# Attention on one core: VectorE's program written out tile by tile, and the closing of a group of four tiles cut into halves over three tiles

## The chip, the core and the metric

The kernel runs on one core of a Trainium2 chip. The metric is the device time of one execution in microseconds, less is better. One core has five engines that run programs of their own and meet at semaphores: TensorE (PE, with its weight loads shown as PEld), VectorE (DVE), ScalarE (ACT), GpSimd (POOL) and SyncE (SP), which in this kernel issues nearly all DMAs.

## The reference, cut to what matters

The program is four layers, run one after the other on x of shape (2, 2048, 512): a transformer block with an attention bias, an adapter, a rotation, and a small feed-forward choice. The change touches the attention of the first layer alone. For each of 2 batches and 16 heads (head size 32) with 2048 queries and keys:

```
scores  = q @ k.T / sqrt(32) + attention_bias[b, h]     # bias: 2 x 16 x 2048 x 2048 float32
scores  = where(mask, -1e30, scores)
probs   = softmax(scores, axis=-1)
context = probs @ v
```

The bias is 537 MB and is read once from memory. It sets the traffic of this stage.

## The kernel before

The four layers are four phases with a barrier between them; attention runs from about 400 to 2840 us of the span. Its unit is a **tile**: 128 queries of one head against all 2048 keys, 16 tiles to a head (q = 0 to 15), 512 tiles in all (t). A tile has four **chunks** of 512 keys (c = 0 to 3), so there are 2048 chunks. Four tiles are a **group** (U = 4, 128 groups): their contexts lie side by side in one PSUM bank, `o_bank[g % 2]`. Eight tiles are an octet (RING = 8 bias buffers).

How one chunk runs:

- SP loads the bias tile t + 8 into `scores` as soon as tile t has been transposed (L625).
- POOL adds a mask to the last 128 columns of each chunk of the bias tile, five tiles ahead (L667, `add_mask`).
- PE writes q times k into one of two banks `s_bank` (L838) and adds the mask of the other 384 columns (L846). The L838 of a chunk waits until VectorE is done with the chunk two before (`scored`), since there are two banks.
- VectorE adds the bias and takes the minimum (L687, `score`). After the four chunks of a tile it makes the row's shift (L692, `row_shift`).
- ACT takes the exponential (L753). PE transposes (L835, L840) seven chunks behind the scores, and ACT copies the result out of PSUM (L760).
- The rest of each probability below bfloat16 is computed by VectorE for c = 0 (L698, `split`) and by POOL for c = 1 to 3 (L676, `b_low`).
- PE multiplies by v twelve chunks behind the scores: L826 with the top part, L827 with the rest. The L826 of c = 1 to 3 waits for POOL's L676.
- When the four tiles of group g are summed up, VectorE **closes** the group: reciprocal of the row sums (L705), scaling (L707), sum of three parts (L714). PE waits with the first product of group g + 2 until group g is scaled (`o_scaled`).
- SP stores the closed group (L617, `store`), and at q = 1 of each head loads q, k and v of the next head: nine DMAs (L592 to L594, `load_head`).

PE runs a program that is written out; in each step it does a transposed block, one L838, three more transposes, eight products with v, one L846. POOL's program is written out too. VectorE's is a loop over octets (`octet`): the first octet is written out, the other 63 are one hardware loop, whose waits compare with registers. `wait_apart` is a wait followed by a semaphore increment as an instruction of its own. SP and ACT keep their loops.

In VectorE's loop the closing of group g stands in tile 4g + 7: reciprocal and scaling between the third and the fourth `score`, the sum behind `row_shift`, just ahead of the next tile. That is tile 3 of an octet for one group and tile 7, the last before the loop turns, for the next.

Of the kernel before, what the change touches and what calls it, by code (L numbers as in the profile page):

```python
# [8 lines left out]
ALU = mybir.AluOpType  # L9
ACT = mybir.ActivationFunctionType  # L10
AX = mybir.AxisListType
# [8 lines left out]
P = 128  # L20
# [3 lines left out]
HD = D // H  # L24
HV = HD + 1
VP = 3 * HV
# [41 lines left out]
def wait(engine, sem, value):  # L68

    if not isinstance(value, int) or value > 0:  # L70
        engine.wait_ge(sem, value)
# [12 lines left out]
def wait_apart(engine, sem, value, gate):  # L84


    engine.wait_ge(sem, value)
    engine.sem_inc(gate, 1)
# [421 lines left out]
U = 4  # L510
RING = 2 * U
# [12 lines left out]
def attention_phase(nc, sp_gate, S, B, io, q2_dram, k2_dram, v_dram, mask8_dram, mask_add_dram, ctx_dram):  # L524
# [7 lines left out]
    NCK = S // BANK  # L532
    NB = BANK // P
    NG = NQ // U
    TILES = B * H * NQ
    GROUPS = TILES // U
    PER_HEAD = NQ * NCK
    PAIR = B * PER_HEAD
# [9 lines left out]
    with ExitStack() as ctx:  # L548
# [18 lines left out]
        denom = sb("b_denom", [P, U, 1])  # L567
        scaled = sb("b_scaled", [P, U, 3, HD])
        ctx_out = [sb(f"b_ctx_out{i}", [P, U, HD]) for i in range(2)]
# [33 lines left out]
        @block.sync  # L603
        def _(sp):
            load_head(sp, 0, 0, 0)
            load_mask(sp, 0, 0, 1, first_mask)
            for w in range(U):
                sp.dma_start(scores[w][:, :], bias_tiles[w]).then_inc(bias_loaded[w], 16)
            load_mask(sp, 0, 1, U, group_mask[0])
            for w in range(U, RING):  # L610
                sp.dma_start(scores[w][:, :], bias_tiles[w]).then_inc(bias_loaded[w], 16)
            for g in range(1, NG):
                load_mask(sp, 0, g * U, (g + 1) * U, group_mask[g])

            def store(g, par):
                wait_apart(sp, ctx_ready, g + 1, sp_gate)
                sp.dma_start(ctx_dram[g], ctx_out[par].rearrange("p u d -> p (u d)")).then_inc(ctx_stored[par], 16)  # L617

            def head(b, h, side, first=False, last=False, batch_ends=False):

                hd = b * H + h
                for q in range(NQ):
                    if not last or q + RING < NQ:
                        wait_apart(sp, transposed, (hd * NQ + q + 1) * NCK, sp_gate)
                        sp.dma_start(scores[q % RING][:, :], bias_tiles[hd * NQ + q + RING]  # L625
                                     ).then_inc(bias_loaded[q % RING], 16)
                    if q == 1 and not last:

                        if not first:
                            wait_apart(sp, pv_done, hd * PER_HEAD, sp_gate)  # L630
                        load_head(sp, *((b + 1, 0) if batch_ends else (b, h + 1)), 1 - side)
                    if batch_ends and q % U == U - 1:
                        wait_apart(sp, masked, hd * NQ + q + 1, sp_gate)
                        load_mask(sp, b + 1, q + 1 - U, q + 1, group_mask[q // U])
                    if q % U == U - 1 and not (first and q == U - 1):
                        store(hd * NG + (q // U - 1), (q // U + 1) % 2)

            for b in range(B):
                head(b, 0, 0, first=b == 0)
                head(b, 1, 1)  # L640
                with sp.Fori(1, H // 2 - 1) as pair:
                    for side in range(2):
                        head(b, pair * 2 + side, side)
                head(b, H - 2, 0)
                head(b, H - 1, 1, last=b == B - 1, batch_ends=b < B - 1)
            store(GROUPS - 1, (GROUPS - 1) % 2)
            for par in range(2):
                sp.wait_ge(ctx_stored[par], (GROUPS // 2) * 16)

# [29 lines left out]
        @block.vector  # L679
        def _(dve):  # L680

            def score(t, w, c):
                cols = slice(c * BANK, (c + 1) * BANK)
                if c == 0:
                    dve.wait_ge(masked, t + 1)
                wait_apart(dve, qk_done, t * NCK + c + 1, dve_gate)
                dve.tensor_tensor_reduce(scores[w][:, cols], s_bank[c % SB][:, :], scores[w][:, cols], -1.0, 3.0e38,  # L687
                                         ALU.add, ALU.min, chunk_min[w % 2][:, c:c + 1]).then_inc(scored, 1)

            def row_shift(t, w):  # L690
                dve.wait_ge(scored, (t + 1) * NCK)
                dve.tensor_scalar(lifted[w % 2][:, :], chunk_min[w % 2][:, :], LIFT, None, ALU.add, ALU.min,  # L692
                                  accum_out=shift[w][:, :]).then_inc(shift_ready, 1)

            def split(t, w):

                dve.wait_ge(copied, t * NCK + 1)
                dve.tensor_tensor(low[w % 2][:, 0, :], t_bank[0][:, :], top[w % 2][:, 0, :], ALU.subtract  # L698
                                  ).then_inc(dve_low, 1)

            def scale_group(g, par):

                parts = o_bank[par][:, 0:U * VP].rearrange("p (u t v) -> p u t v", u=U, t=3)
                dve.wait_ge(pv_done, (g + 1) * (U * NCK))
                dve.reciprocal(denom[:, :, :], parts[:, :, 0, HD:HV]).then_inc(inverted, 1)  # L705
                dve.wait_ge(inverted, g + 1)
                dve.tensor_tensor(scaled[:, :, :, :], parts[:, :, :, 0:HD],  # L707
                                  denom[:, :, :].unsqueeze(3).to_broadcast([P, U, 3, HD]), ALU.mult
                                  ).then_inc(o_scaled, 1)

            def sum_group(g, par, stores):
                wait(dve, ctx_stored[par], stores)
                dve.wait_ge(o_scaled, g + 1)
                dve.tensor_reduce(ctx_out[par][:, :, :], scaled.rearrange("p u t d -> p u d t"), AX.X, ALU.add  # L714
                                  ).then_inc(ctx_ready, 1)

            def octet(o, first):


                for w in range(RING):  # L720
                    t = o * RING + w
                    g, par = o * 2 + (w // U - 1), (w // U + 1) % 2
                    closes = w % U == U - 1 and not (first and w < U)
                    dve.wait_ge(bias_loaded[w], o * 16 + 16)
                    score(t, w, 0)
                    score(t, w, 1)
                    if not (first and w < 2):
                        split(t - 2, (w - 2) % RING)
                    score(t, w, 2)
                    if closes:  # L730
                        scale_group(g, par)
                    score(t, w, 3)
                    row_shift(t, w)
                    if closes:
                        sum_group(g, par, (o - 1 if w < U else o) * 16)

            octet(0, True)
            with dve.Fori(1, TILES // RING) as o:
                octet(o, False)
            split(TILES - 2, RING - 2)  # L740
            split(TILES - 1, RING - 1)
            last = GROUPS - 1
            scale_group(last, last % 2)
            sum_group(last, last % 2, (GROUPS // 2 - 1) * 16)

        @block.scalar
        def _(act):
# [34 lines left out]
        def _(pe):  # L782
# [28 lines left out]
            def contexts(h, i):  # L811

                r = i - PV_LAG
                t, c = r // NCK, r % NCK
                side, u, par = r // PER_HEAD % 2, t % U, t % 2
                out = o_bank[t // U % 2][:, u * VP:(u + 1) * VP]
                if u == 0 and c == 0 and (not isinstance(h, int) or h * PAIR + r >= 2 * U * NCK):
                    pe.wait_ge(o_scaled, h * (PAIR // (U * NCK)) + (t // U - 1))
                if c == 0:
                    pe.wait_ge(dve_low, h * (PAIR // NCK) + (t + 1))  # L820
                else:
                    pe.wait_ge(pool_low, h * (PAIR // NCK * (NCK - 1)) + (t * (NCK - 1) + c))
                for k in range(NB):
                    keys = slice(k * P, (k + 1) * P)
                    block_v = vh[side][:, c * NB + k, :]
                    pe.matmul(out, top[par][:, c, keys], block_v, start=(c == 0 and k == 0), stop=False)  # L826
                    last = pe.matmul(out[:, 0:2 * HV], low[par][:, c, keys], block_v[:, 0:2 * HV], start=False,  # L827
                                     stop=(c == NCK - 1 and k == NB - 1))
                last.then_inc(pv_done, 1)
# [952 lines left out]
```

## Time and profile before

| | |
|---|---|
| median of 3 runs | 4652.44 us (4648.49 to 4656.04) |
| the profiled execution | 4648.42 us |
| its span, first to last instruction | 4646.6 us |
| mean granted TensorE clock | 0.976 |
| PE, PEld busy | 4346.2 us (94%), 3242.7 us (70%) |
| DVE, ACT, POOL busy | 2729.6 us (59%), 2688.2 us (58%), 2614.8 us (56%) |
| bytes over DMA | 794.14 MB, mean 171 GB/s over the span |

The profile is of one execution, and the sums below are made against its 4648.42 us. Busy times are unions of the instructions' times; matmuls overlap one another, so a busy PE is not PE at its peak. Shares of the whole span mix four phases; the attention phase has to be looked at by itself.

### The profile page before, as it was taken

Reading aid. Unit: us, or ns where it says so; the run is one execution under the profiler, and the core shown is the slowest. Engines: PE = TensorE matmul, PEld = TensorE weight load, DVE = VectorE, ACT = ScalarE, POOL = GpSimd, SP = SyncE. Lnnn points to the kernel's source line nnn. Section 1 sums busy time; section 2 is a strip of 40 time slices with the busy share of each in tenths; the row PEclk is TensorE's granted clock in tenths of the full one; section 3 lists DMA queues with packets and bytes.
Section 4 is the critical chain, followed back from the end, with each engine's and each line's share of the span. In section 5 each row is a group of like instructions: output and inputs, shape, how many; then the busy total and the mean of one; then the engine's idle time right before and its main releaser. Section 6 shows DMA issues by size and latency. Waiting matters only on the chain. (4 is left out here: it accounts for less than half of the span.)

```text
span 4646.6 us, 100317 instructions
## 1 busy us (share of the span) xinstructions
PE 4346.2 (94%) x34769; PEld 3242.7 (70%) x34769; DVE 2729.6 (59%) x7249; ACT 2688.2 (58%) x3823; POOL 2614.8 (56%) x2388
## 2 busy tenths in 40 slices
PE   7886999999999999999999996999999996999998
PEld 6665888888888888888888885555555552444443
DVE  5654778777777777777777775122222214554453
ACT  4444989999999989989999995111111111222221
POOL 6564989888888989888988885000000001222220
PEclk9998999999999999999999998999999997999999
DMA  5779787877777887878787875011111003000000
GB/s 206 249 233 310 251 266 247 271 252 266 251 270 258 297 275 253 269 248 271 247 272 251 266 252 162 18 27 27 27 27 27 9 10 141 19 27 18 27 18 18
DMA packets 266978, 794.14 MB, mean 171 GB/s; under 512 B 85920, under 2 KB 135600, under 8 KB 191280
## 3 DMA queue, kind: packets, MB, share of 16 engines
q1 hardware_dynamic: 265520, 776.55, 50.2%
q10 hardware_dynamic: 1152, 12.98, 0.7%
q8 instruction: 257, 4.21, 0.4%
q14 instruction: 49, 0.40, 0.0%
HBM read 698.87 MB, written 90.58 MB: 170 GB/s over the span
## 5 line engine op out<-in xcount | busy, mean ns | idle before, releaser
L687 DVE CUSTOM_DVE_ANT_0 b_scores<-b_s_bank,b_scores 128x512 f32<-128x512 f32 x2048 | 1404.8, 688 | 524.1 <-PE b_s_bank L846 451.0
L676 POOL TENSOR_TENSOR b_low<-b_probs 128x512 f16<-128x512 f32 x1536 | 1573.6, 1042 | 152.3 <-ACT b_probs L760 117.5
L760 ACT ACTIVATE b_probs<-b_t_bank 128x512 f32<-128x512 f32 x2048 | 1214.8, 594 | 253.0 <-PE b_t_bank L840 183.3
L753 ACT ACTIVATE b_scores<-b_scores,b_shift 128x1024 f32<-128x1024 f32 x1024 | 1169.3, 1142 | 20.3 <-DVE b_lifted L692 20.3
L838 PE MATMUL b_s_bank<-b_kst,b_qst 128*128 128x512 f32 x2046 | 994.3, 486 | 27.5 <-DVE b_chunk_min L687 19.5
L840 PE MATMUL b_t_bank<-b_ident,b_scores 128*128 128x128 f32 x6144 | 1003.3, 272 | 0.0
L826 PE MATMUL b_o_bank<-b_vh,b_probs 128*128 128x99 bf16 x8192 | 890.9, 208 | 11.7 <-POOL b_low L676 11.7
L840 PEld LDWEIGHTS b_t_bank<-b_ident,b_scores 128*128 128x128 f32 x6144 | 796.4, 140 | 144.3 <-issue 0.5
L827 PE MATMUL b_o_bank<-b_vh,b_low 128*128 128x66 bf16 x8192 | 862.8, 193 | 0.0
L826 PEld LDWEIGHTS b_o_bank<-b_vh,b_probs 128*128 128x128 bf16 x8192 | 711.5, 97 | 14.6 <-POOL b_low L676 14.4
L667 POOL TENSOR_TENSOR b_scores<-b_scores,b_mask_add 128x512 f32<-128x512 f32 x512 | 597.3, 1167 | 162.4 <-DMA b_scores<-in_fside 141.7
L827 PEld LDWEIGHTS b_o_bank<-b_vh,b_low 128*128 128x128 f16 x8192 | 665.1, 98 | 23.0
L846 PE MATMUL b_s_bank<-b_mask,b_mask_diag 128*128 128x384 fp8e4 x2046 | 670.3, 328 | 0.0
L835 PE MATMUL b_t_bank<-b_ident,b_scores 128*128 128x128 f32 x2048 | 559.0, 273 | 0.0
L1029 POOL TENSOR_TENSOR c_x1b<-c_x,c_b_row 128x512 f32<-128x512 f32 x32 | 43.7, 1393 | 818.5 <-DMA x<-c_x1b 803.2
L838 PEld LDWEIGHTS b_s_bank<-b_kst,b_qst 128*128 128x128 f32 x2046 | 387.4, 189 | 144.9 <-DVE b_chunk_min L687 76.7
L1135 PE MATMUL c_y_bank<-c_w,c_ff 128*128 128x512 f32 x1024 | 440.9, 592 | 1.6 <-DVE c_ff L1072 1.6
L1165 PE MATMUL c_f_bank<-c_hT,c_w 128*128 128x512 f32 x1536 | 366.4, 402 | 20.3 <-ACT c_hT L1101 20.3
L1135 PEld LDWEIGHTS c_y_bank<-c_w,c_ff 128*128 128x128 f32 x1024 | 194.5, 190 | 246.4 <-issue 244.4
L1165 PEld LDWEIGHTS c_f_bank<-c_hT,c_w 128*128 128x128 f32 x1536 | 299.2, 195 | 86.1 <-issue 14.0
L698 DVE TENSOR_TENSOR b_low<-b_t_bank,b_probs 128x512 f16<-128x512 f32 x512 | 351.1, 686 | 3.8 <-ACT b_probs L760 3.8
L835 PEld LDWEIGHTS b_t_bank<-b_ident,b_scores 128*128 128x128 f32 x2048 | 289.7, 141 | 0.2
(204 smaller groups left out, 4253.3 us busy)
## 6 DMA issues: line engine op xcount, KB each, us to landing
b_scores<-in_fside SPq DMA_DIRECT2D x512, 1024.0 KB, 5.2
b_qst<-q SPq DMA_DIRECT2D x128, 256.0 KB, 8.2
b_kst<-k SPq DMA_DIRECT2D x128, 256.0 KB, 8.7
q<-a_parts SPq DMA_DIRECT2D x32, 512.0 KB, 5.0
k<-a_parts SPq DMA_DIRECT2D x32, 512.0 KB, 9.8
v<-a_v_out ACTq DMA_DIRECT2D x8, 1584.0 KB, 5.2
b_vh<-v SPq DMA_DIRECT2D x32, 396.0 KB, 12.7
a_x_in<-in_x SPq DMA_DIRECT2D x8, 1024.0 KB, 6.1
```

Of the source, the lines that this page charges most:

```text
L676: pool.tensor_tensor(low[t % 2][:, c, :], probs[t % 2][:, c, :], top[t % 2][:, c, :], ALU.subtract).then_inc(pool_low, 1)
L687: dve.tensor_tensor_reduce(scores[w][:, cols], s_bank[c % SB][:, :], scores[w][:, cols], -1.0, 3.0e38, ALU.add, ALU.min, chunk_min[w % 2][ ...
L753: act.activation(scores[w][:, cols], scores[w][:, cols], ACT.Exp, bias=shift[w][:, 0:1], scale=-1.0).then_inc(exp_done, 1)
L760: act.activation(probs[w % 2][:, c, :], t_bank[c][:, :], ACT.Copy).then_inc(copied, 1)
L826: pe.matmul(out, top[par][:, c, keys], block_v, start=(c == 0 and k == 0), stop=False)
L827: last = pe.matmul(out[:, 0:2 * HV], low[par][:, c, keys], block_v[:, 0:2 * HV], start=False, stop=(c == NCK - 1 and k == NB - 1))
L835: pe.transpose(out, source, ident[:, :])
L838: pe.matmul(s_out[:, :], q_in, k_in, start=True, stop=False)
L840: last_turn = pe.transpose(out, source, ident[:, :])
L846: pe.matmul(s_out[:, 0:BY_PE], mask_diag[:, :], m_in, start=False, stop=True).then_inc(qk_done, 1)
L1135: last = pe.matmul(y_bank[s][:, :], ff[:, k, s * P:(s + 1) * P], w2[:, k, :], start=(k == 0), stop=(k == KF - 1))
L1165: out = pe.matmul(f_bank[f % 2][:, :], w1[:, wp, k, f * P:(f + 1) * P], hT[:, hp, k, :], start=(i == 0), stop=(i == len(passes) - 1))
```

## The change

VectorE's loop over octets is gone: its program is written out for all 512 tiles, with constants in its waits. The closing of a group is cut up and begins in the same place, but ends later. The reciprocal stays in tile 4g + 7, behind the third `score`. The scaling moves to tile 4g + 8, in two halves of two tiles each: one behind the first `score`, one behind the third. The sum moves to tile 4g + 9, in two halves at the same places. `o_scaled` and `ctx_ready` now count two to a group, and the waits on them are doubled. SP stores a group two tiles later (at q = 1, 5, 9, 13 instead of 3, 7, 11, 15). No other engine's program is moved.

```diff
-                    if q % U == U - 1 and not (first and q == U - 1):
-                        store(hd * NG + (q // U - 1), (q // U + 1) % 2)
+                    if q % U == 1 and not (first and q < 2 * U):
+                        store(hd * NG + (q // U - 2), q // U % 2)
...
+            def invert_group(g):
                 dve.wait_ge(pv_done, (g + 1) * (U * NCK))
-                dve.reciprocal(denom[:, :, :], parts[:, :, 0, HD:HV]).then_inc(inverted, 1)
+                dve.reciprocal(denom[:, :, :], group_parts(g)[:, :, 0, HD:HV]).then_inc(inverted, 1)
+
+            def scale_half(g, half):
+                us = slice(half * (U // 2), (half + 1) * (U // 2))
                 dve.wait_ge(inverted, g + 1)
-                dve.tensor_tensor(scaled[:, :, :, :], parts[:, :, :, 0:HD],
-                                  denom[:, :, :].unsqueeze(3).to_broadcast([P, U, 3, HD]), ALU.mult
+                dve.tensor_tensor(scaled[:, us, :, :], group_parts(g)[:, us, :, 0:HD],
+                                  denom[:, us, :].unsqueeze(3).to_broadcast([P, U // 2, 3, HD]), ALU.mult
                                   ).then_inc(o_scaled, 1)
...
+            def sum_half(g, half):
+                us = slice(half * (U // 2), (half + 1) * (U // 2))
+                if g >= 2 and half == 0:
+                    dve.wait_ge(ctx_stored[g % 2], g // 2 * 16)
+                dve.wait_ge(o_scaled, g * 2 + half + 1)
+                dve.tensor_reduce(ctx_out[g % 2][:, us, :], scaled[:, us, :, :].rearrange("p u t d -> p u d t"), AX.X,
+                                  ALU.add).then_inc(ctx_ready, 1)
+
+            for t in range(TILES):
+                w = t % RING
+                dve.wait_ge(bias_loaded[w], (t // RING + 1) * 16)
+                score(t, w, 0)
+                g = t // U - 2
+                if t % U == 0 and g >= 0:
+                    scale_half(g, 0)
+                if t % U == 1 and g >= 0:
+                    sum_half(g, 0)
+                score(t, w, 1)
+                if t >= 2:
+                    split(t - 2, (w - 2) % RING)
+                score(t, w, 2)
+                if t % U == U - 1 and t >= U:
+                    invert_group(t // U - 1)
+                if t % U == 0 and g >= 0:
+                    scale_half(g, 1)
+                if t % U == 1 and g >= 0:
+                    sum_half(g, 1)
+                score(t, w, 3)
+                row_shift(t, w)
```

Rows of the two programs show where things stand. Numbers of buffers are left out; in the changed kernel L687 has become L688, L692 L693, L698 L699, L705 L707, L707 L712 and L714 L721.

VectorE before, the last tile of the loop's body, from the reciprocal to the turn of the loop (the next instruction is the first `score` of the next octet):

```order
L705 RECIPROCAL b_denom<-b_o_bank 128x4 [waits b_pv_done]
L707 TENSOR_TENSOR b_scaled<-b_o_bank,b_denom 128x384 [waits b_inverted]
L87 REGISTER_ALU
L687 ISA b_scores,b_chunk_min<-b_s_bank,b_scores 128x512 [waits b_qk_done]
L687 ISA b_chunk_min 128x1
L691 REGISTER_ALU
L692 TENSOR_SCALAR b_lifted,b_shift<-b_chunk_min 128x4 [waits b_scored]
L714 TENSOR_REDUCE b_ctx_out<-b_scaled 128x128 [waits b_o_scaled,b_ctx_stored0]
L738 REGISTER_ALU
L738 COMPARE_AND_BRANCH
```

VectorE in the changed kernel, the tile behind the one with the reciprocal, from its first to its fourth `score`:

```order
L688 ISA b_scores,b_chunk_min<-b_s_bank,b_scores 128x512 [waits b_qk_done,b_bias_loaded4,b_masked]
L688 ISA b_chunk_min 128x1
L712 TENSOR_TENSOR b_scaled<-b_o_bank,b_denom 128x192 [waits b_inverted]
L688 ISA b_scores,b_chunk_min<-b_s_bank,b_scores 128x512 [waits b_qk_done]
L688 ISA b_chunk_min 128x1
L699 TENSOR_TENSOR b_low<-b_t_bank,b_probs 128x512 [waits b_copied]
L688 ISA b_scores,b_chunk_min<-b_s_bank,b_scores 128x512 [waits b_qk_done]
L688 ISA b_chunk_min 128x1
L712 TENSOR_TENSOR b_scaled<-b_o_bank,b_denom 128x192 [waits b_inverted]
L688 ISA b_scores,b_chunk_min<-b_s_bank,b_scores 128x512 [waits b_qk_done]
```

The scaling has left the tile of the reciprocal, and each half has a `score` ahead of it and one behind it; the sum stands the same way in the tile after that, and the branch is gone.

SP, from the last DMA of a head's load to the end of that head, as the difference of the two programs (`-` before, `+` changed; L625 loads a bias tile, L617 stores a group):

```order
 L594 DMA b_vh<-v 128x4x396
-L625 DMA b_scores<-in_fside 128x2048 [waits b_transposed] x2
-L617 DMA context<-b_ctx_out 128x128 [waits b_ctx_ready]
-L625 DMA b_scores<-in_fside 128x2048 [waits b_transposed] x4
-L617 DMA context<-b_ctx_out 128x128 [waits b_ctx_ready]
-L625 DMA b_scores<-in_fside 128x2048 [waits b_transposed] x4
-L617 DMA context<-b_ctx_out 128x128 [waits b_ctx_ready]
-L625 DMA b_scores<-in_fside 128x2048 [waits b_transposed] x4
-L617 DMA context<-b_ctx_out 128x128 [waits b_ctx_ready]
+L617 DMA context<-b_ctx_out 128x128 [waits b_ctx_ready]
+L625 DMA b_scores<-in_fside 128x2048 [waits b_transposed] x4
```

One store of each head has moved from behind two bias tiles to directly behind the head's load, ahead of the bias tile that SP loads at q = 2.

## Rows read from the trace of the kernel before

**Rows 1.** 1000 to 1500 us: busy PE, PEld, DVE, ACT, POOL; clock, DMA share, GB/s.

```profile
1000.00:1500.00 500.00, 495.66 (x5937) 436.69 (x5936) 397.35 (x1246) 451.19 (x637) 443.86 (x425) 1.00 0.77 258
```

**Rows 2.** Groups by line, 500 to 2800 us: busy us, mean ns | idle before.

```profile
L687 DVE CUSTOM_DVE_ANT_0 b_scores<-b_s_bank,b_scores 128x512 f32<-128x512 f32 x1948 | 1336.1, 688 | 451.1 <-PE b_s_bank L846 420.3 <-issue 14.8 <-POOL b_scores L667 1.6
...
L838 PE MATMUL b_s_bank<-b_kst,b_qst 128*128 128x512 f32 x1947 | 943.4, 485 | 17.7 <-DVE b_chunk_min L687 16.0
...
L838 PEld LDWEIGHTS b_s_bank<-b_kst,b_qst 128*128 128x128 f32 x1947 | 367.5, 189 | 128.1 <-DVE b_chunk_min L687 69.6
```

**Rows 3.** Timeline of PE, eight L838: start us, us, engine, line, operation.

```profile
1394.64 0.47 PE L838 MATMUL b_s_bank<-b_kst,b_qst 128*128 128x512 f32 x1
...
1468.81 0.48 PE L838 MATMUL b_s_bank<-b_kst,b_qst 128*128 128x512 f32 x1
...
1470.05 0.47 PE L838 MATMUL b_s_bank<-b_kst,b_qst 128*128 128x512 f32 x1
...
1488.93 0.50 PE L838 MATMUL b_s_bank<-b_kst,b_qst 128*128 128x512 f32 x1
...
1512.91 0.48 PE L838 MATMUL b_s_bank<-b_kst,b_qst 128*128 128x512 f32 x1
...
1514.05 0.48 PE L838 MATMUL b_s_bank<-b_kst,b_qst 128*128 128x512 f32 x1
...
1523.20 0.48 PE L838 MATMUL b_s_bank<-b_kst,b_qst 128*128 128x512 f32 x1
...
1545.45 0.47 PE L838 MATMUL b_s_bank<-b_kst,b_qst 128*128 128x512 f32 x1
```

**Rows 4.** Timeline of DVE, a closing in tile 3 of an octet.

```profile
1526.70 0.56 DVE L707 TENSOR_TENSOR b_scaled<-b_o_bank,b_denom 128x384 f32<-128x384 f32 x1
...
1528.09 0.60 DVE L714 TENSOR_REDUCE b_ctx_out<-b_scaled 128x128 f32<-128x384 f32 x1
1528.60 0.68 DVE L687 CUSTOM_DVE_ANT_0 b_scores<-b_s_bank,b_scores 128x512 f32<-128x512 f32 x1
```

**Rows 5.** Timeline of DVE, the first score behind the loop's turn.

```profile
1509.86 0.69 DVE L687 CUSTOM_DVE_ANT_0 b_scores<-b_s_bank,b_scores 128x512 f32<-128x512 f32 x1 [0.24 <-issue]
```

**Rows 6.** Timeline of DVE, second to fourth score of a tile without closing.

```profile
1515.51 0.69 DVE L687 CUSTOM_DVE_ANT_0 b_scores<-b_s_bank,b_scores 128x512 f32<-128x512 f32 x1 [0.43 <-PE b_s_bank L846]
...
1516.73 0.68 DVE L687 CUSTOM_DVE_ANT_0 b_scores<-b_s_bank,b_scores 128x512 f32<-128x512 f32 x1
...
1517.78 0.69 DVE L687 CUSTOM_DVE_ANT_0 b_scores<-b_s_bank,b_scores 128x512 f32<-128x512 f32 x1 [0.37 <-PE b_s_bank L846]
```

**Rows 7.** Timeline of SP: last DMA of a head's load, the next bias tiles.

```profile
1494.26 0.43 SPq L594 DMA_DIRECT2D b_vh<-v  x1
1494.84 4.91 SPq L625 DMA_DIRECT2D b_scores<-in_fside  x2
```

**Rows 8.** Timelines of POOL and PE, where that bias tile is awaited.

```profile
1509.59 1.15 POOL L667 TENSOR_TENSOR b_scores<-b_scores,b_mask_add 128x512 f32<-128x512 f32 x1 [3.50 <-DMA b_scores<-in_fside]
1510.70 3.04 POOL L676 TENSOR_TENSOR b_low<-b_probs 128x512 f16<-128x512 f32 x3
...
1512.42 0.21 PE L826 MATMUL b_o_bank<-b_vh,b_probs 128*128 128x99 bf16 x1
```

**Rows 9.** The same place in the second and in the last but one head.

```profile
527.30 2.04 POOL L676 TENSOR_TENSOR b_low<-b_probs 128x512 f16<-128x512 f32 x2
...
528.73 0.21 PE L826 MATMUL b_o_bank<-b_vh,b_probs 128*128 128x99 bf16 x1
...
2720.34 2.03 POOL L676 TENSOR_TENSOR b_low<-b_probs 128x512 f16<-128x512 f32 x2
...
2721.43 0.22 PE L826 MATMUL b_o_bank<-b_vh,b_probs 128*128 128x99 bf16 x1 [0.18 <-POOL b_low L676]
```

**Rows 10.** DMA by queue and issue, 500 to 2500 us.

```profile
DMA packets 105272, 526.94 MB, mean 263 GB/s; under 512 B 12480, under 2 KB 43968, under 8 KB 43968
...
context<-b_ctx_out SPq DMA_DIRECT2D x105, 64.0 KB, 5.5
```

More of the change, by code:

```diff
@@ L615, in store @@
             def store(g, par):
-                wait_apart(sp, ctx_ready, g + 1, sp_gate)
+                wait_apart(sp, ctx_ready, g * 2 + 2, sp_gate)
                 sp.dma_start(ctx_dram[g], ctx_out[par].rearrange("p u d -> p (u d)")).then_inc(ctx_stored[par], 16)
@@ L645, in _ @@
                 head(b, H - 1, 1, last=b == B - 1, batch_ends=b < B - 1)
-            store(GROUPS - 1, (GROUPS - 1) % 2)
+            for g in range(GROUPS - 2, GROUPS):
+                store(g, g % 2)
             for par in range(2):
@@ L699, in split, with group_parts @@
                                   ).then_inc(dve_low, 1)
-            def scale_group(g, par):
-                parts = o_bank[par][:, 0:U * VP].rearrange("p (u t v) -> p u t v", u=U, t=3)
+            def group_parts(g):
+                return o_bank[g % 2][:, 0:U * VP].rearrange("p (u t v) -> p u t v", u=U, t=3)
+            def invert_group(g):
                 dve.wait_ge(pv_done, (g + 1) * (U * NCK))
-                dve.reciprocal(denom[:, :, :], parts[:, :, 0, HD:HV]).then_inc(inverted, 1)
+                dve.reciprocal(denom[:, :, :], group_parts(g)[:, :, 0, HD:HV]).then_inc(inverted, 1)
@@ L709, in scale_group @@
                                   ).then_inc(o_scaled, 1)
[L711 to L735, printed above, removed]
@@ L737, in _ @@
-            octet(0, True)
-            with dve.Fori(1, TILES // RING) as o:
-                octet(o, False)
+            def sum_half(g, half):
[5 more added lines that the diff above has]
+                                  ALU.add).then_inc(ctx_ready, 1)
@@ L740, in _ @@
             split(TILES - 2, RING - 2)
             split(TILES - 1, RING - 1)
-            last = GROUPS - 1
-            scale_group(last, last % 2)
-            sum_group(last, last % 2, (GROUPS // 2 - 1) * 16)
+            for g in range(GROUPS - 2, GROUPS):
+                if g == GROUPS - 1:
+                    invert_group(g)
+                for half in range(2):
+                    scale_half(g, half)
+                for half in range(2):
+                    sum_half(g, half)
         @block.scalar
@@ L817, in contexts @@
                 if u == 0 and c == 0 and (not isinstance(h, int) or h * PAIR + r >= 2 * U * NCK):
-                    pe.wait_ge(o_scaled, h * (PAIR // (U * NCK)) + (t // U - 1))
+                    pe.wait_ge(o_scaled, (h * (PAIR // (U * NCK)) + (t // U - 1)) * 2)
                 if c == 0:
```

## The prediction

> **What bounds the kernel now.** I began with the busy times in a stretch of attention: TensorE (PE) is busy 495.66 of 500 us at a granted clock of 1.00, ACT comes next with 451, POOL with 444, VectorE with 397 [rows 1]. So PE sets the pace, and an edit is worth what it takes out of PE's program or makes PE wait. The groups by line say who makes it wait: the L838 of a chunk stands 69.6 us (its weight load) and 16.0 us (the matmul) for VectorE's `score`, while VectorE stands 420.3 us for PE [rows 2]. VectorE has time on the whole and lacks it at some places.
>
> Waits of matmuls understate this, since a held matmul also stretches what lies around it. The distance between L838, one per chunk, does not. Two tiles without closing take 1514.05 to 1523.20, 9.15 us, so 4.58 a tile. Two whole heads take 1394.64 to 1545.45, so 75.40 a head [rows 3]. Sixteen plain tiles are 73.28; the first chunk of a head takes 1.24 (1468.81 to 1470.05) where a quarter of a plain tile is 1.15, 0.09 more, whatever VectorE does. That is 73.37, and the four closings of a head cost PE 75.40 - 73.37 = 2.03 us.
>
> What is to be seen at a closing: scaling 0.56 and sum 0.60 lie in one tile, and the next `score` starts 0.51 behind the start of the sum [rows 4]. At the loop's turn 0.24 us come on top in which VectorE waits for nothing that the profile shows ("issue") [rows 5].
>
> **The change, part by part.**
>
> *The halves.* A half has 192 elements a partition; no row shows one. Above it is bounded by the whole: it pushes the next `score` by 0.51 us. Below by nothing. Between: a 512-wide L687 takes 0.69 and the 384-wide L707 0.56 [rows 2, 4], 1.0 ns an element, so a half is 0.19 shorter: 0.37 for scaling, 0.41 for the sum. Of the whole sum 0.60 - 0.51 = 0.09 lay under the next instruction, so a half pushes by 0.28 or 0.32. Where it lands, VectorE idles: 0.43 us ahead of the second `score` of a plain tile, 0.37 ahead of the fourth [rows 6]. All four halves fit, so I cost them at nothing. Their cover is that idle time. If it were gone, the third `score` (which starts without idle time behind `split`) would be late next, and behind it the L838 two chunks on, so PE. The reciprocal stays in its place, now alone in a 0.37 gap.
>
> At the upper bound, 0.51 in gaps of 0.43 and 0.37, two tiles of each group would lose about 0.1 us: 128 x 2 x 0.1 = 26 us.
>
> The Trainium skill ("VectorE: DVE Perf Modes", section "The TRN2 errata") speaks against halves: a VectorE instruction pays a fixed latency, so it advises tiles of 512 elements and more. Its formula for a float32 `tensor_tensor`, (N + 151)/0.96 ns, gives 0.56 us for 384, as the row has it, and 0.36 for 192. By it the closings keep VectorE busy about 0.4 us longer a group, some 50 us in all, which would count only if VectorE set the pace; as the rows stand it does not, and the sum is the same by both.
>
> *The loop's turn.* Its 0.24 us goes, 63 times; it is part of the 2.03. A longer program has to be brought in; PE's and POOL's are written out already, and no L838 waits for anything but VectorE [rows 2]. I cost it at nothing. The Trainium skill ("Runtime: NRT & Kernel Launch", section "Instruction fetch mechanics") has straight code streamed ahead and a taken branch breaking that; the 0.24 agrees.
>
> *Waits.* `o_scaled` comes in tile 4g + 8 instead of 4g + 7; PE wants it twelve chunks behind the scores of tile 4g + 8, near tile 4g + 11. `ctx_ready` comes in tile 4g + 9; SP asks for it when that tile is transposed, seven chunks on. Neither can hold anyone. ACT at 451/500 of a 4.71 us tile is 4.25, POOL with one L667 and three L676 back to back 1510.70 + 3.04 - 1509.59 = 4.15 [rows 8]; both fit in 4.58.
>
> *So PE runs every tile in 4.58:* 32 heads x 2.03 = 65 us off.
>
> *What a faster PE runs into.* In 31 of the 32 heads SP loads the next head at q = 1, its last DMA at 1494.26, and the bias tile of q = 2 at 1494.84 [rows 7]. POOL starts on that tile at 1509.59 after idling 3.50 for the DMA, 14.75 us after the issue; it is the queue working off the head's load, so landing hangs on when that load was issued. Then L667 and one L676, done at 1510.70 + 1.04 = 1511.74, and PE takes the result at 1512.42 [rows 8]: 0.68 us to spare. Where PE waits there, as in the last but one head, it starts 0.05 to 0.06 behind the L676 (2720.34 + 1.04, then 2721.43). In the second head the distance is 0.39 (527.30 + 1.04, then 528.73) [rows 9]. Over the 30 heads from the second to that one it lies between 0.06 and 0.99, mean 0.30: a spare of only 0.24 us.
>
> Between the L838 at 1488.93, ahead of the head's load, and that at 1512.91, behind this product, lie 20 chunks with two closings: 23.98 us, where five plain tiles are 22.90 [rows 3]. The load is issued when tile q = 1 is transposed, ahead of both closings, so PE arrives 1.08 us earlier at a result that does not. Besides, the store of a group now stands in SP's queue between the load and that bias tile: 64 KB at the mean 263 GB/s is 0.25 us [rows 10]. Bounds: nothing, and 4.0 us if 128 rows cost what the bias tile's 128 rows do (1 MB at 263 GB/s). I take 0.25: 16 bias tiles and a head's load are some 19 MB, which fill the 0.77 DMA share of 75.40 us at 335 GB/s and leave a store no microseconds [rows 1]. SP's own time for the store costs nothing, as the queue is far behind.
>
> PE then waits 1.08 + 0.25 - 0.24 = 1.09 us a head longer than today: 31 x 1.09 = 34 us given back.
>
> *Sum:* 4648.4 (the profiled execution, 1.8 above its span) - 65 + 34 = 4617. The median of the runs shown is 4.0 above that execution; a median may again lie some us above, and I say 4618. A change within 0.2% (9 us) is what a measurement of this kernel can't tell from none.
>
> **The rivals.**
> - *The whole gain:* the transfer is no limit, PE's earlier arrival is absorbed: 4583. For it: most heads show no wait of PE there today. Against: spares of 0.24 us on the mean, and POOL's 3.50 idle ends with the DMA. 14 in 100; with part of it, 4583 to 4604.
> - *The closings still hold PE:* halves near the upper bound, or VectorE's written-out program waits for its code about as long as at the loop's turns: 4617 + 26 = 4643, hardly a change. Against: gaps of 0.37 and 0.43, and PE's and POOL's programs. 11 in 100.
> - *Slower, by the store:* each us by which it delays the bias tile behind a head's load costs 31 us. From 0.25 + 1.0 us on nothing is gained; at half of the bound, 2.0 us, the time is 4617 + 31 x 1.75 = 4671. For it: it is short rows of 512 bytes in the one queue at its fullest moment. Against: the DMA share above. 9 in 100.
> - *As forecast:* 66 in 100, 4605 to 4632.
>
> **How the numbers follow.** From 4590 to 4645 lie the forecast, about a third of the first rival and most of the second: 8 in 10. Faster by over 0.2%: the forecast and the first rival, 0.80; within: the second, 0.11; slower: the third, 0.09.
>
> **What would show it.** Scaling 128x192 near 0.37 us and sum near 0.41; no "issue" ahead of `score`; the wait of L838 for `score` nearly gone from its 85.6 us; 4.58 us over any tile but the one behind a head's load; a wait of PE for POOL's L676 once in nearly every head, about 1 us; the bias tile's landing a quarter of a us later against the load's issue. I am wrong if L838 still waits at the closings, or if PE meets no wait behind the load, or if that wait is several us.

## The result, and the profile after

The changed kernel takes 4636.67 us, median of 6 runs (4631.13 to 4641.44), against 4650.47 us (4643.01 to 4658.12) for the kernel before in the same rounds. The ratio is 0.9971, with an interval of 0.9961 to 0.9981: some 13.5 us less, where 32 were forecast. It went the forecast way, by less than half, and past 4632, where the forecast's own range ended; the wider range, 4590 to 4645, still holds it.

The profiled execution took 4631.13 us with a span of 4629.3, so 17.3 less than the one before. Who waits for whom between 500 and 2750 us (engine, tile and line, releaser: us in total, times, longest us):

```profile
POOL b_scores L668 <- DMA b_scores<-in_fside: 134.6, 31, 6.3
...
PEld b_o_bank L835 <- POOL b_low L677: 31.7, 30, 2.9
PE b_o_bank L835 <- POOL b_low L677: 24.6, 27, 2.7
...
PEld b_s_bank L847 <- DVE b_chunk_min L688: 6.2, 16, 0.5
DVE b_scores L688 <- issue: 1.3, 4, 0.4
PE b_s_bank L847 <- DVE b_chunk_min L688: 1.3, 8, 0.2
```

The wait of L847 (L838 before) for VectorE's score, 69.6 and 16.0 us in [rows 2], is down to 6.2 and 1.3, and the "issue" ahead of the score, 14.8, to 1.3. In their place PE waits for POOL's L677 in nearly every head, 27 times and 24.6 us. The closing takes what was estimated, by the groups by line in the same window:

```profile
L721 DVE TENSOR_REDUCE b_ctx_out<-b_scaled 128x64 f32<-128x192 f32 x240 | 88.8, 370 | 0.0
L712 DVE TENSOR_TENSOR b_scaled<-b_o_bank,b_denom 128x192 f32<-128x192 f32 x240 | 84.8, 353 | 0.0
```

So the halves fit, and PE meets the wait behind the head's load. What doesn't fit is the plain tile. L847 at the two ends of two tiles with neither a load nor a reciprocal's tile between, and at the starts of the second and the last head (timeline of PE):

```profile
484.57 0.47 PE L847 MATMUL b_s_bank<-b_kst,b_qst 128*128 128x512 f32 x1
...
1509.51 0.48 PE L847 MATMUL b_s_bank<-b_kst,b_qst 128*128 128x512 f32 x1
...
1518.74 0.48 PE L847 MATMUL b_s_bank<-b_kst,b_qst 128*128 128x512 f32 x1
...
2735.87 0.47 PE L847 MATMUL b_s_bank<-b_kst,b_qst 128*128 128x512 f32 x1
```

Two tiles take 9.23 us, 4.615 each, where [rows 3] have 4.58 (4.578 unrounded, the median over all plain tiles). A head takes (2735.87 - 484.57)/30 = 75.04, so 0.57 less than the 75.61 of the same 30 heads before, (2754.48 - 486.29)/30:

```profile
486.29 0.47 PE L838 MATMUL b_s_bank<-b_kst,b_qst 128*128 128x512 f32 x1
...
2754.48 0.47 PE L838 MATMUL b_s_bank<-b_kst,b_qst 128*128 128x512 f32 x1
```

And the excess sits in one place of the tile. Timeline of VectorE, from the end of one tile into the next, and of PE the two L855 (L846 before) that the two scores wait for:

```profile
1509.43 0.16 DVE L693 TENSOR_SCALAR_CACHE_REDUCE b_lifted<-b_chunk_min 128x4 f32<-128x4 f32 x1
1509.51 0.08 DVE L693 DVE_READ_ACCUMULATOR b_lifted<-b_chunk_min 128x1 f32 x1
1509.94 0.69 DVE L688 CUSTOM_DVE_ANT_0 b_scores<-b_s_bank,b_scores 128x512 f32<-128x512 f32 x1 [0.34 <-PE b_s_bank L855]
...
1510.97 0.69 DVE L688 CUSTOM_DVE_ANT_0 b_scores<-b_s_bank,b_scores 128x512 f32<-128x512 f32 x1 [0.33 <-PE b_s_bank L855]
```

```profile
1509.32 0.33 PE L855 MATMUL b_s_bank<-b_mask,b_mask_diag 128*128 128x384 fp8e4 x1
...
1510.45 0.33 PE L855 MATMUL b_s_bank<-b_mask,b_mask_diag 128*128 128x384 fp8e4 x1
```

The first score of the tile starts 1509.94 - 1509.65 = 0.29 us behind the end of its L855, the second 1510.97 - 1510.78 = 0.19. In the kernel before the first score starts 0.19 behind too:

```profile
1514.37 0.69 DVE L687 CUSTOM_DVE_ANT_0 b_scores<-b_s_bank,b_scores 128x512 f32<-128x512 f32 x1 [0.23 <-PE b_s_bank L846]
```

```profile
1513.86 0.33 PE L846 MATMUL b_s_bank<-b_mask,b_mask_diag 128*128 128x384 fp8e4 x1
```

What VectorE's sequencer does in that time stands in the trace too (start us, ns, instruction, the semaphores it waits for and increments by number: 163 is `qk_done`, 150 `masked`, 154 and 155 `bias_loaded` of the tile's buffer, 175 the gate). The changed kernel:

```
1509.687 21  L87 EVENT_SEMAPHORE  $S[163]>=
1509.762 50  L88 EVENT_SEMAPHORE  $S[155]>= $S[150]>= $S[175]++
1509.939 692 L688 CUSTOM_DVE_ANT_0
```

and the kernel before:

```
1513.987 45  L685 ALU_OP  $S[154]>=
1514.080 40  L87 ALU_OP  $S[150]>=
1514.225 21  L88 EVENT_SEMAPHORE  $S[163]>= $S[175]++
1514.373 692 L687 CUSTOM_DVE_ANT_0
```

In the loop the waits for bias and mask ride on register instructions that run while PE is still at work; the wait for PE comes last. Written out with constants there are no such instructions. The three waits are packed into two semaphore instructions, and the wait for PE came first: the two that have long been met are carried out behind it, some 0.1 us late. By the median over all tiles, 294 ns against 189. Theory W says that this is the missing 18 us (512 x 0.035).

### The profile page after: what moved, and what is told of

The parts are those of the page before. It is cut to its first block and busy times, and to the rows that moved or that the text cites. A ratio compares the mean times of both kernels' runs of the same rounds, so it can differ in the third digit from the quotient of the medians.

```text
span 4629.3 us, 97547 instructions
## 1 busy us (share of the span) xinstructions
PE 4328.7 (94%) x34769; PEld 3246.9 (70%) x34769; DVE 2744.5 (59%) x7505; ACT 2682.1 (58%) x3823; POOL 2605.7 (56%) x2388
## 5 line engine op out<-in xcount | busy, mean ns | idle before, releaser
L688 DVE CUSTOM_DVE_ANT_0 b_scores<-b_s_bank,b_scores 128x512 f32<-128x512 f32 x2048 | 1410.9, 689 | 499.7 <-PE b_s_bank L855 415.5
L677 POOL TENSOR_TENSOR b_low<-b_probs 128x512 f16<-128x512 f32 x1536 | 1568.5, 1042 | 128.8 <-ACT b_probs L769 98.1
L847 PE MATMUL b_s_bank<-b_kst,b_qst 128*128 128x512 f32 x2046 | 992.6, 485 | 11.0 <-DMA b_mask_add<-mask_add 6.1
L835 PE MATMUL b_o_bank<-b_vh,b_probs 128*128 128x99 bf16 x8192 | 891.7, 208 | 31.1 <-POOL b_low L677 31.0
L835 PEld LDWEIGHTS b_o_bank<-b_vh,b_probs 128*128 128x128 bf16 x8192 | 711.2, 98 | 39.0 <-POOL b_low L677 39.0
L855 PE MATMUL b_s_bank<-b_mask,b_mask_diag 128*128 128x384 fp8e4 x2046 | 671.0, 328 | 0.0
L847 PEld LDWEIGHTS b_s_bank<-b_kst,b_qst 128*128 128x128 f32 x2046 | 388.2, 190 | 101.2 <-DVE b_chunk_min L688 11.6
L699 DVE TENSOR_TENSOR b_low<-b_t_bank,b_probs 128x512 f16<-128x512 f32 x512 | 351.3, 686 | 4.5 <-ACT b_probs L769 4.5
```

The source lines that it names most:

```text
L677: pool.tensor_tensor(low[t % 2][:, c, :], probs[t % 2][:, c, :], top[t % 2][:, c, :], ALU.subtract).then_inc(pool_low, 1)
L847: pe.matmul(s_out[:, :], q_in, k_in, start=True, stop=False)
L855: pe.matmul(s_out[:, 0:BY_PE], mask_diag[:, :], m_in, start=False, stop=True).then_inc(qk_done, 1)
```

## The experiments

Ratios are to the kernel before, run in the same rounds, with 95% intervals. Stalls "behind the load" are the time by which the step in question is longer than its neighbours, summed over 31 heads of the profiled execution: 6.5 us before, 30.2 changed.

**One redundant wait less.** VectorE's wait for the bias tile is implied by its wait for POOL's mask.

```diff
             for t in range(TILES):
                 w = t % RING
-                dve.wait_ge(bias_loaded[w], (t // RING + 1) * 16)
                 score(t, w, 0)
```

> The changed kernel, with VectorE's own wait for the bias tile left out (the wait for POOL's mask, which itself waits for the bias tile, stays and implies it). Theory W: in the written-out program the first score of a tile goes through a second semaphore instruction, with the waits for bias and mask, only after its wait for PE, so it starts 294 ns behind PE instead of 189, and a plain tile takes 4.614 us instead of 4.578. With one wait less the 294 should fall to some 190 to 220, a plain tile to about 4.58, L847 should no longer wait for the score, and of the 18 us some 6 should go back into the wait behind a head's load: about 4625. Rival H: the step is longer since the halves fill VectorE's gaps; then the 294 may move but the tile stays at 4.61 and the time at 4637.

Measured: 4625.77 us, ratio 0.9956 (0.9942 to 0.9969). The remaining two waits and the increment are one instruction, and the first score starts 176 ns behind PE (median). L846 (L838 before) two plain tiles apart (timeline of PE):

```profile
1509.21 0.48 PE L846 MATMUL b_s_bank<-b_kst,b_qst 128*128 128x512 f32 x1
...
1518.37 0.48 PE L846 MATMUL b_s_bank<-b_kst,b_qst 128*128 128x512 f32 x1
```

9.16 us, 4.58 a tile, with the halves in their places. The stall behind the load grew from 30.2 to 36.2 us: of 18 us, 6 went back, as expected. The halves, still there, are not what makes the tile longer, so Rival H is out.

**The same wait in another place.** To tell the place from the wait as such, all waits are kept:

```diff
-                dve.wait_ge(bias_loaded[w], (t // RING + 1) * 16)
+                if t == 0:
+                    dve.wait_ge(bias_loaded[0], 16)
                 score(t, w, 0)
...
                 score(t, w, 3)
+                if t + 1 < TILES:
+                    dve.wait_ge(bias_loaded[(t + 1) % RING], ((t + 1) // RING + 1) * 16)
                 row_shift(t, w)
```

> The changed kernel with every wait kept, but VectorE's wait for the next tile's bias put ahead of the row shift of the tile before, where it is met long since. Theory W (the first score is late since a second semaphore instruction with waits already met is carried out behind its wait for PE): first score near 189 ns as without that wait, plain tile 4.58 us, about 4626. Rival (the wait as such costs, wherever it stands): first score or row shift some 0.1 us late, plain tile 4.61, about 4637.

Measured: 4618.88 us, ratio 0.9942 (0.9928 to 0.9955). Two plain tiles (timeline of PE):

```profile
1503.83 0.48 PE L850 MATMUL b_s_bank<-b_kst,b_qst 128*128 128x512 f32 x1
...
1512.99 0.48 PE L850 MATMUL b_s_bank<-b_kst,b_qst 128*128 128x512 f32 x1
```

Again 9.16. The row shift pays instead, as its group shows (idle before it 65.2 us, 16.6 in the changed kernel), and that holds nobody:

```profile
L693 DVE TENSOR_SCALAR_CACHE_REDUCE b_lifted<-b_chunk_min 128x4 f32<-128x4 f32 x481 | 75.5, 157 | 65.2 <-DVE b_chunk_min L688 1.9
```

So it is where the wait stands. Why this run is 7 us faster than the one without the wait was not settled; their intervals overlap, and of the 5.1 us between the two profiled executions only 2.1 lie in the attention.

**Written out, closings left whole.** The kernel before with one line changed:

```diff
-            with dve.Fori(1, TILES // RING) as o:
+            for o in range(1, TILES // RING):
                 octet(o, False)
```

> The kernel before with nothing changed but VectorE's loop written out; the closings stay whole and in place. Theory W: the turn of the loop no longer adds its 0.24 us to two closings of a head (0.48 us a head less), but the 12 plain tiles of a head are 0.036 us longer (0.43 more): no change within 5 us of the kernel before, 294 ns at the first score of every tile. Rival (my forecast, that writing out costs nothing): 15 us less than before, first score at 189 ns. Rival F (code has to be fetched): slower than before, with waits of VectorE for nothing the profile shows.

Measured: 4640.34 us, ratio 0.9978 (0.9969 to 0.9987), 10 us less than before, between Theory W and the forecast's rival. The first score is at 293 ns (median) and a plain tile takes 4.61 us, as W says. Two plain tiles, 9.22 us (timeline of PE):

```profile
1564.90 0.48 PE L838 MATMUL b_s_bank<-b_kst,b_qst 128*128 128x512 f32 x1
...
1574.12 0.48 PE L838 MATMUL b_s_bank<-b_kst,b_qst 128*128 128x512 f32 x1
```

The tile behind a turn of the loop fell from 5.16 to 4.82 us, and the one behind the other closing, which I had taken as unchanged, from 5.01 to 4.86: a register instruction of the loop had lain there too, and with it the sum started 0.11 us behind the read of the row shift, where it now follows at once. Per head that is 2 x (0.34 + 0.15) less and 12 x 0.035 more, 0.56 us, 18 in all, of which about 7 went into the stall behind the load (13.2 us). Theory W's longer tile is there, without any halves; its time was missed, since my price of the loop was too low.

**Halves in the loop.** The changed kernel's closing, in the hardware loop of the kernel before:

```diff
+            octet(0, True)
+            octet(1, False)
+            with dve.Fori(2, TILES // RING) as o:
+                octet(o, False)
```

with `scale_half`, `sum_half` and `invert_group` called in `octet` at the places of the changed kernel.

> The halves laid over three tiles as in the changed kernel, but in VectorE's hardware loop over octets (the first two octets written out). Theory W: the first score stays at 189 ns, plain tiles at 4.578 us, the closings hide, and 31 us go (the 65 of the forecast less 34 behind the heads' loads): about 4619, ratio 0.9935, with longer waits for POOL behind the loads than in the changed kernel. The turn of the loop (0.24 us) now lies in VectorE's own gap ahead of a tile and costs at most 0.1 us, 60 times. Rival H: as the changed kernel, 4637, ratio 0.997.

Measured: 4629.46 us, ratio 0.9957 (0.9943 to 0.997), 10 us short of the expectation. The plain tile is as W says (timeline of PE, two tiles, 9.16 us):

```profile
1507.93 0.48 PE L854 MATMUL b_s_bank<-b_kst,b_qst 128*128 128x512 f32 x1
...
1517.09 0.48 PE L854 MATMUL b_s_bank<-b_kst,b_qst 128*128 128x512 f32 x1
```

The turn of the loop costs more than I gave it. Timeline of VectorE at one turn:

```profile
1497.87 0.08 DVE L693 DVE_READ_ACCUMULATOR b_lifted<-b_chunk_min 128x1 f32 x1
1498.63 0.69 DVE L688 CUSTOM_DVE_ANT_0 b_scores<-b_s_bank,b_scores 128x512 f32<-128x512 f32 x1 [0.68 <-PE b_s_bank L862]
```

The score starts 0.76 us behind the read, and 0.32 within an octet (1514.05 to 1514.37 in the kernel before). The profile lays the idle time to PE; the instructions of the turn lie in it. Of the two turns of a head one falls into the stall behind the load; behind the other (q = 0) the tile takes 4.84 us by the median, and 4.55 in the run with one wait less; for all turns that is an estimate of 0.29 x 62 = 18 us. Against that, some 26 us came back behind the loads (a stall of 32 us against 6.5) where 34 were expected; together that is the 10 us. So a turn costs more than the 0.24 us of [rows 5]; the closing had covered the rest. Whether the halves are better off outside the loop is not shown: 4629 lies between the 4637 of the changed kernel and the 4626 and 4619 of the two runs above, and the intervals overlap.

**The head's load laid over the head.** The changed kernel with

```diff
-                    if q == 1 and not last:
+                    if q in (1, 3, 5, 7, 9) and not last:
...
-                        if not first:
+                        if not first and q == 1:
                             wait_apart(sp, pv_done, hd * PER_HEAD, sp_gate)
-                        load_head(sp, *((b + 1, 0) if batch_ends else (b, h + 1)), 1 - side)
+                        load_head(sp, *((b + 1, 0) if batch_ends else (b, h + 1)), 1 - side, (q // 2,))
```

where the last argument picks one pair of q and k, or v.

> The changed kernel, with the next head's load laid over the head: one pair of q and k at q = 1, 3, 5 and 7, v at q = 9, instead of nine DMAs at q = 1. Theory G (give-back): the waits of PE for POOL behind the head's load, 30 us in all in the changed kernel, go away, POOL's wait for bias tiles too: 4637 - 30 = 4607, ratio 0.990. Rival: the queue is short on the whole and not at that place; then the wait is only spread and the time stays at 4637.

Measured: 4600.83 us, ratio 0.9895 (0.988 to 0.991). The waits, 500 to 2750 us:

```profile
POOL b_scores L671 <- DMA b_scores<-in_fside: 9.5, 7, 3.8
...
PEld b_o_bank L838 <- POOL b_low L680: 0.9, 1, 0.9
PE b_o_bank L838 <- POOL b_low L680: 0.6, 1, 0.6
```

POOL's wait for bias tiles falls from 134.6 to 9.5 us and PE's wait for POOL from 24.6 to 0.6. The bytes are the same; only the place of the load was wrong. 36 us less than the changed kernel.

**The same in the kernel before.**

> The kernel before, with nothing changed but the next head's load laid over q = 1, 3, 5, 7, 9. Theory G: in the kernel before the closings held PE back long enough to cover most of the load; PE waited 6.5 us there in all, so 6 us less, 4645, ratio 0.9987. Rival: the load costs as much before as in the changed kernel, then 30 us less, ratio 0.9935.

Measured: 4642.28 us, ratio 0.9985 (0.9976 to 0.9994), some 7 us. POOL's wait fell from 122.4 to 6.1 us there as well, and brought next to nothing, since the closings held PE back meanwhile. In the kernel before, and in this run:

```profile
POOL b_scores L667 <- DMA b_scores<-in_fside: 122.4, 31, 6.3
```

```profile
PEld b_s_bank L841 <- DVE b_chunk_min L690: 68.3, 207, 0.6
...
POOL b_scores L670 <- DMA b_scores<-in_fside: 6.1, 2, 3.4
```

**Both.** The changed kernel without the redundant wait and with the load laid over the head.

> The changed kernel with both: VectorE's own wait for the bias tile left out (implied by the wait for the mask) and the next head's load laid over q = 1 to 9. If the two losses are separate, the tile falls from 4.613 to 4.579 everywhere and nothing is given back: 4601 - 18 = 4583, ratio 0.9855, which is the whole gain that the forecast started from (65 us off the closings). If they overlap, it stays above 4590.

Measured: 4582.47 us, ratio 0.9855 (0.984 to 0.987): 67 us less than the kernel before, 54 less than the change alone. The starts of the second and the last head (timeline of PE):

```profile
483.84 0.47 PE L849 MATMUL b_s_bank<-b_kst,b_qst 128*128 128x512 f32 x1
...
2693.28 0.47 PE L849 MATMUL b_s_bank<-b_kst,b_qst 128*128 128x512 f32 x1
```

73.65 us a head, where sixteen plain tiles and the 0.09 of the first chunk were 73.37 in the forecast. The two losses are separate and together they are what the change did not bring.

## Why the prediction missed

- *The closings cost 2.03 us a head, and the halves hide.* Right. L847 hardly waits for the score any more, the halves take 0.353 and 0.370 us (0.37 and 0.41 estimated), and with both losses out the time is 4582 where the forecast's arithmetic without give-back was 4583. The formula of the Trainium skill ("VectorE: DVE Perf Modes", "The TRN2 errata") gave 0.36 for the scaling; the trace agrees, and going against the Trainium skill's advice there on small tiles cost nothing here, as the added time lies in VectorE's gaps. By that formula of the Trainium skill, taken for the sum too, the added time is an estimated 2 x (2 x 0.357 - 0.557) = 0.31 us a group, not the 0.4 that the prediction drew from it. Measured, it is 0.29, and it does not enter the prediction's sum.
- *Written out, the program costs nothing* ("I cost it at nothing", and with it "So PE runs every tile in 4.58"). This is the step that failed. A plain tile went from 4.578 to 4.615, 0.035 us by the medians, 512 times: 18 us. I had priced the loop's turn and the fetching of code, and had not looked at what the loop's waits ride on. The order of the program shows it: a row in the changed VectorE has three waits on one `score` ("waits b_qk_done,b_bias_loaded4,b_masked"). The two runs with that wait gone or moved bring the tile back to 4.58. The loop's turn was mis-sized beside it, though its 0.24 us does not enter the sum by itself: written out, the tile behind a turn is 0.34 us shorter. And nothing bears out that the 0.24 was a fetch of code ("the 0.24 agrees"): between 500 and 2750 us the kernel before has 59 turns, and no instruction packet of its second queue (21 in that time) starts within 1 us of one.
- *What a faster PE runs into.* Right in kind. PE waits for POOL behind the load in every one of 31 heads (the shortest time from L677's end to the L835 of its result, 0.06 to 0.99 us in the 30 heads of the prediction, is now 0.06 in all), and the run with the load laid over the head removes it. The size was forecast as 34 us more than before; it is 30.2 - 6.5 = 24 in the changed kernel, and 30 and 32 in the two runs with the wait gone or moved, whose tiles take 4.58. Most of the difference belongs to the step above: a slower tile brings PE later to the place (five tiles, 0.18 us a head, 5 us). The store's 0.25 us was too much: from the landing of the head's last DMA to POOL's start on the bias tile the median head takes 2.69 us, 2.55 before, so 0.14.
- *The sum.* Of the two profiled executions: -65 from the closings, +18 from the waits' order, +24 behind the loads, and about +5 in 16 scattered steps; -18, where the spans differ by 17.3. Forecast: -65 + 34 = -31.
- *The rivals.* None of the three came. The second had a price of the right size (26 us) for a wrong cause: halves near their upper bound, or waiting for code; at most the 5 us of scattered steps are of its kind. That the time still lies between 4590 and 4645 is luck: the 18 us had no term, and the range reached that far for the second rival's sake.

What the runs don't show: what the 16 steps of some 0.3 us more are. In them 18 scores start 0.34 to 0.37 us later than usual behind their L855. The traces do show that these belong to places in VectorE's written-out program. The same 18 scores are late in the run with the load laid over the head, whose DMAs come at other times; each place of the first 256 tiles comes again 256 tiles later; and outside the closings the kernel before has no such score. The first score of tile 58, 0.66 us behind the end of its L855 instead of 0.29, in the changed kernel and in that run (L858 there; timelines of PE and VectorE):

```profile
683.23 0.33 PE L855 MATMUL b_s_bank<-b_mask,b_mask_diag 128*128 128x384 fp8e4 x1
...
684.22 0.69 DVE L688 CUSTOM_DVE_ANT_0 b_scores<-b_s_bank,b_scores 128x512 f32<-128x512 f32 x1 [0.71 <-PE b_s_bank L855]
```

```profile
680.38 0.33 PE L858 MATMUL b_s_bank<-b_mask,b_mask_diag 128*128 128x384 fp8e4 x1
...
681.37 0.69 DVE L691 CUSTOM_DVE_ANT_0 b_scores<-b_s_bank,b_scores 128x512 f32<-128x512 f32 x1 [0.71 <-PE b_s_bank L858]
```

The second queue of instruction packets carries 87 packets between 500 and 2750 us against 21 before, and behind each of the 18 scores one starts within 0.6 to 6.1 us. So a fetch of code is likely, but it was not tried.

## What to carry to other kernels

An edit that takes stalls out of one engine moves the others nearer to whatever those stalls had covered; look up how much a burst of loads has to spare before counting the gain, and lay the burst out too (alone it brought 7 us here, with the edit 36). When a loop is written out, look at what its waits ride on: here three waits ahead of one instruction were packed in an order that is not the code's, and two that were long met came behind the one that mattered. A wait that another implies should be dropped, and one that is met early should stand ahead of an instruction nobody waits for.

## What the runs showed of the hardware

- A second semaphore instruction, with its waits already met, delays a VectorE instruction by about 0.105 us (294 against 189 ns); at the tile's first score, which holds L838 two chunks on, a third of that reaches the path (0.035 us a tile).
- Two waits and an increment in one semaphore instruction cost nothing against one wait and an increment (176 against 189 ns).
- The changed kernel's written-out VectorE program has fixed places where a score starts some 0.35 us late: 18 scores in 496 tiles, the same 18 in two kernels whose DMAs come at other times.
- In the run with the halves in the loop, a turn of VectorE's hardware loop kept the next score until 0.76 us behind the read ahead of it, where 0.32 is usual. The Trainium skill ("Advanced Engine Details and Errata", "Control Flow Timing") has about 108 ns for a compare-and-branch; here the branch's record is 56 ns, and the next instruction starts 0.23 us behind it, so the turn as a whole costs more than the figure.
